# Attention stacks read as 64-row halves for the first eight heads

## What was changed

The helper that `maxima` and `exps` take their operands from now cuts the two-head stacks to the 64 rows of the head. Rows 64 to 127 are read for an odd head, rows 0 to 63 for an even one. The number and order of the matmuls and their columns stay, and so do the stacks and what writes them.

```diff
                     h = st.g * GROUP + st.k
                     if h < PICKED:
-                        return PQ[:, h // 2, h % 2, :], PK[K_SET[st.attn]][:, h // 2, :]
+                        half = slice(64 * (h % 2), 64 * (h % 2) + 64)
+                        return PQ[half, h // 2, h % 2, :], PK[K_SET[st.attn]][half, h // 2, :]
                     return SQ[0:rows, h - PICKED, :], SK[K_SET[st.attn]][0:rows, h - PICKED, :]
```

## The program it belongs to

```python
scores = jnp.einsum('bhqd,bhkd->bhqk', q, k) / jnp.sqrt(jnp.float32(dh))
attn = jax.nn.softmax(scores, axis=-1)
out = jnp.einsum('bhqk,bhkd->bhqd', attn, v)
```

## Baseline

| what | before |
|---|---|
| time, median of 3 runs | 263.14 us (262.68 to 263.96) |
| the profiled execution's own time | 264.76 us |
| its span, slowest core (core 4) | 263.0 us |
| spans of the eight cores | 260.5 to 263.0 us |
| TensorE matmul busy | 233.9 us, 89% |
| VectorE busy | 156.7 us, 60% |
| ScalarE busy | 126.7 us, 48% |
| GpSimd busy | 48.4 us, 18% |
| matmuls of maxima on `PK`, `PQ` (line 1172) | 96, 16.5 us busy together |
| matmuls of scores on `PQ`, `PK` (line 1205) | 96, 18.6 us busy together |

### One profiled run, no edit

One profiled execution on the slowest core, in us unless ns is written; L12 is line 12 of the kernel. 1 busy time (PEld: TensorE's weight loads), 2 busy tenths in 40 slices (PEclk: granted clock), 3 DMA queues, 4 the chain that ended last, 5 costly groups with the idle time before them and its releaser, 6 DMA issues. The chain is left out here.

```text
span 263.0 us, 4964 instructions; the slowest of 8 cores (260.5 to 263.0 us)
## 1 busy us (share of the span) xinstructions
PE 233.9 (89%) x1802; PEld 153.3 (58%) x1817; DVE 156.7 (60%) x553; ACT 126.7 (48%) x268; POOL 48.4 (18%) x123
## 2 busy tenths in 40 slices
PE   8769988899898899978979797998998899899995
PEld 3546554565474786546545464545644464489995
DVE  6786447974526773799666574567914792442111
ACT  6565833277135656135842212235871268354552
POOL 7065023101132110301404321310201011110000
PEclk9999999799999999999999999999999999999999
DMA  6240697500001240015010000002500100000000
GB/s 151 59 139 1 124 343 227 173 3 11 22 0 25 43 156 3 0 34 159 4 30 1 2 0 0 0 9 50 164 4 1 32 0 1 2 0 0 2 0 20
DMA packets 10367, 13.13 MB, mean 50 GB/s; under 512 B 1136, under 2 KB 7400, under 8 KB 10216
## 3 DMA queue, kind: packets, MB, share of 16 engines
q1 hardware_dynamic: 10200, 12.79, 17.6%
q10 hardware_dynamic: 144, 0.04, 0.1%
HBM read 10.27 MB, written 0.13 MB: 40 GB/s over the span
## 5 line engine op out<-in xcount | busy, mean ns | idle before, releaser
L1642 ACT ACTIVATE P<-ST 128x512 f32<-128x512 f32 (+1 forms) x96 | 51.6, 583 | 13.3 <-PE ST L1224 8.0
L2235 DVE TENSOR_REDUCE NEG<-SA 128x2 f32<-128x512 f32 x48 | 29.4, 678 | 1.5 <-PE SA L1172 1.5
L977 PE MATMUL SA<-max_pick,identb 128*128 128x512 bf16 x114 | 29.0, 379 | 0.5
L2231 DVE CUSTOM_DVE_ANT_0 HB<-SA,mask_q 128x256 f32<-128x256 f32 x64 | 22.9, 421 | 3.8 <-PE SA L1172 3.6
L1270 PE MATMUL W<-P,V 128*32 128x256 f32 (+1 forms) x384 | 23.9, 376 | 0.5 <-DVE KR L2117 0.4
L1779 POOL TENSOR_TENSOR RS<-MV,minus_half 128x2 f32<-128x2 f32 x15 | 10.6, 707 | 73.5 <-DVE MV L2021 73.5
L1172 PE MATMUL SA<-PK,PQ 128*128 128x256 bf16 (+1 forms) x96 | 16.5, 276 | 6.1 <-ACT PQ L1617 1.7
L1726 ACT ACTIVATE HB<-ST,COL 128x256 f32<-128x256 f32 x32 | 15.1, 474 | 12.7 <-PE ST L1327 11.7
L1821 POOL TENSOR_SCALAR HL<-NEG 128x8 bf16<-128x8 f32 x24 | 5.7, 236 | 83.1 <-DVE NEG L2235 42.5
L1617 ACT ACTIVATE PQ<-W,ones_row 64x512 bf16<-64x512 f32 x20 | 13.6, 682 | 12.6 <-PE W L1101 12.4
L1205 PE MATMUL ST<-PQ,PK 128*128 128x256 bf16 x96 | 18.6, 271 | 0.5 <-issue 0.4
(11 more groups left out here) (295 smaller groups left out, 441.6 us busy)
## 6 DMA issues: line engine op xcount, KB each, us to landing
EXPERT<-in_expert_mats SPq DMA_DIRECT2D x8, 512.0 KB, 5.0
ROW<-in_rows SPq DMA_DIRECT2D x1, 1220.0 KB
SQ<-Q SPq DMA_DIRECT2D x36, 32.0 KB
MAT<-in_mats SPq DMA_DIRECT2D x2, 512.0 KB, 8.2
MAT<-in_mats SPq DMA_DIRECT2D x1, 768.0 KB, 13.3
MAT<-in_mats SPq DMA_DIRECT2D x1, 704.0 KB, 4.7
SK<-K SPq DMA_DIRECT2D x18, 32.0 KB
ROW<-in_rows SPq DMA_DIRECT2D x1, 576.0 KB, 5.6
```

The lines of the kernel that those rows point to most:

```text
L977: pe.matmul(SA[0][:, :], identb[:, :], max_pick[:, :, :].rearrange("p j c -> p (j c)"), start=True, stop=True)
L1642: act.activation(P[:, *probs(st.g, st.k, 0, used)], ST[n % EXP_BANKS][:, 0:used], ACT.Exp, scale=ATTN_SCALE).then_inc(sem["prob"], 1)
L2231: ins = dve.tensor_tensor_reduce(out=masked_scores[:, 2 * (n % 2) + qt, :], in0=tile[:, qt, :], in1=mask_q[:, st.mask, qt, :], scale=1.0, ...
L2235: ins = dve.tensor_reduce(dst, tile, AX.X, ALU.max)
```

## On the chip

Slower: a run takes 9.0% more time than it did.

The changed kernel took 288.03 us (median of 5 runs, 285.59 to 288.32), against 263.96 us for the kernel before in the same session (262.68 to 265.1). The ratio is 1.090, 95% interval 1.087 to 1.094: 24 us slower, far outside the range forecast.

The account below looks back on a forecast made before the run. TensorE was taken to set the pace where scores are computed, VectorE in the maxima. To 263.1 us it added 7 (scores) and 1 (maxima), less 0.5 (overlap): about 270.5; predicted 270.0 us, range 262.5 to 276.

Parts of the forecast that it names:

- the first mechanism: Where scores are computed and TensorE sets the pace, added changes of tile shape cost TensorE time and lengthen the kernel.
- a round trip: On TensorE, going from full matmuls into another tile shape (0.08 us lost) and back (0.09 us): about 0.17 us.
- the two places that it was read from: Kernel before, around the values' 32-column tiles: going in 0.30 us against 0.22, going out 0.31 against 0.22.
- the scores' 56 round trips: Score matmuls of 48 heads, one each, two for the eight causal ones: 9.5 us, three quarters on the path, 7 us.
- the maxima's 35 round trips: In the maxima, some 35 more round trips, mostly hidden behind VectorE: 1 us.
- 0.5 us won by overlap: Neighbouring tiles in different halves overlap between adjacent maxima, about 0.1 us per pair of heads; never within scores: 0.5 us gained.
- halving the rows does nothing by itself: A matmul's time goes by the columns that it streams, so half the rows free nothing; no term in the sum.

## Looking back

### Why the prediction was wrong

The forecast was slower, 270.0 us with a range up to 276; the measured time was 288.03. The direction and the first mechanism held, the size did not.

**The main cause, in two parts.** The profiled spans of the slowest core went from 263.0 to 284.6 us, 21.6 us. The first part is the shape. The matmuls on the two-head stacks turned from full-height into 64-row tiles amid full-height ones, and each change of shape costs TensorE 0.10 us. With the clock kept up by 18 added matmuls the cores took 273.0 us, against about 260.6 us before at full clock, 12.4 us more. The changed kernel itself points to the same: its fastest core took 277.3 us with some 10 us at half clock (0.018 x 2 x 277.3), its slowest 284.6 us with 27, and a straight line through the two gives 273.1 us for a core that never loses the clock, an estimate. The second part is the clock. The slowest core took 284.6 us instead of 273.0, 11.6 us more, because TensorE ran at 1.2 GHz for some 27 us in all, a mean clock of 0.952 (0.048 x 2 x 284.6). The slowest core before was itself 2.4 us above 260.6, and 12.4 + 11.6 - 2.4 = 21.6. Of these 2.4 us its own spell at half clock (0.006 x 2 x 263.0 = 3.2 us) explains 1.6 at most; another core took 262.4 us at full clock, and why isn't shown. The medians lie further apart, 24.1 us: in the median run the slowest core of the changed kernel had a clock of 0.946 and took 286.3 us.

**The forecast said that a round trip, from full-height tiles to others and back, costs about 0.17 us.** Near, and in part by luck. Of the two places that it was read from, both with 32-column tiles, the second isn't clean: the weight load behind the values' tiles followed a wait for GpSimd.

```profile
59.91 0.11 PEld L1236 LDWEIGHTS W<-identb,HL 128*128 128x128 bf16 x2 [0.41 <-POOL HL L1822]
```

Between full and half height a round trip takes 0.20 us of TensorE's time (a head's turn went from 0.66 to 0.86 us). That it is the shape, a test isolates: with 64 rows for even heads, cores at full clock took 266.4 to 266.8 us, and with 65 rows, one more, 260.1 to 261.3. The Trainium skill (TensorEngine Tiling, Key Properties) states that changing the tiling mode drains the engine; these runs agree for rows in that each change costs 0.10 us, and the drain itself isn't seen in them.

**It put three quarters of the scores' 56 round trips on the path, 7 us.** Somewhat low: with half height in the scores alone the kernel lost 9.3 us at full clock, 0.17 us a round trip, which is more than three quarters of 0.20.

**It took the maxima's 35 round trips as mostly hidden, 1 us, less 0.5 us won by overlap.** Too low. 12.4 - 9.3 leaves about 3 us, and with half height in the maxima alone a core with a clock of 0.993 was 4.3 us longer. Overlap is real (three heads' maxima in 0.60 us instead of 0.81), but it comes where TensorE then waits for VectorE's reductions; no run shows that it pays anything back.

With 12.4 us for these terms instead of 7.5 the forecast would have come to 275.5 us, still inside its range. What put the time outside is the next step.

**It held that halving the rows does nothing by itself.** This is the step that failed. The forecast said that fewer rows free nothing, and its sum had no term for what they do to the clock, 11.6 us on the slowest core. Reading 65 rows in all eight heads, with no change of shape, made the kernel 1.4% slower (268.49 us; 0.7 to 2.0%), all on cores whose clock fell: the one core that kept it took 260.4 us, as before. There odd heads computed with the even heads' data; with 65 rows for even heads alone, where nothing else changes, 18 of 40 cores lost clock, against 1 of 64 before. The kernel before had few spells, but not none: two of its cores had one at half clock in the second attention. Half-height maxima, alone, put every core below full clock (0.975 to 0.993), half-height scores alone did so clearly on one core of eight (0.993). With both, the spells are longer and more, and the two parts cost 24.1 us together where they measured 9.0 and 8.1 us alone; that the changes of shape lengthen the spells would fit, but no run isolates it.

**What stays open.** Why core 0 stayed at the lower level for about 17 us from 132 us on, five other cores for only 3 us at about the same place, and cores 3 and 4 had spells of 10 us at other places, wasn't tried. Nor was whether it is the rows in use or the value zero in them that counts: the kernel before read real keys against zero queries there.

### What to carry to other kernels

A matmul on half of the rows isn't shorter here (0.39 us against 0.38 in the timelines). It can gain only where its neighbour in the queue is in the other half, and, as far as argued and not shown here, where TensorE sets the pace. Amid full-height matmuls each change of shape costs a fixed time, 0.10 us here. So rather keep the tile full-height: 65 rows took that cost away, and all 128 kept the clock best. Sorting tiles of one shape together might help too; it wasn't tried. Before dropping zero rows from TensorE, look at the granted clock of the next stretches: this kernel had a mean of 0.99 to 1.00 with an occasional spell, and fewer rows were enough for many spells. A spell is paid where TensorE is the bound.

### What the runs showed of the hardware

- 64 rows make a half-height tile and 65 a full-height one: 0.31 and 0.32 us a step against 0.21 and 0.22.
- A weight load of 64 rows is hardly shorter than one of 128: a median of 95 ns on the scores' line after, 98 ns before.
- At nearly the same number of matmuls (46 to 49) and busy time (5.38 to 5.43 us of 8, but for one core of the kernel before with 41 and 6.05), the clock halved behind the stretch in which 65 rows were read on six of eight cores, and on none of eight where 128 were read.
- With 65 rows for every second of the eight heads, at the same shape and the same results, 18 of 40 cores had a mean clock below 0.999, against 1 of 64 with 128 rows.
- Eighteen added matmuls of 512 columns, about 4 us of TensorE's time at 0.22 us each (an estimate), took 9 us off the kernel (288.03 to 278.83 us, in two sessions).
